# A decoder layer on one core: the expert input's norm weight applied in a scaled copy, its token scale multiplied by ScalarE, and products moved in TensorE's order

## The chip, the cores and the metric

One core of one Trainium2 chip runs the whole kernel as one launch. The metric is device time in microseconds (us), the median of repeated runs.

## The reference, cut to what matters

Four rows (sequences) of 1024 tokens and 256 features go through a selective-scan block, a cross attention and a mixture of eight experts, each after a layer norm and with a residual sum. The change touches the input of the experts:

```python
xc = x.astype(jnp.bfloat16)
xf = xc.astype(jnp.float32)
rms = jnp.mean(xf * xf, axis=-1, keepdims=True)
normed = (xf * jax.lax.rsqrt(rms + EPS) * norm_weight).astype(jnp.bfloat16)
nf = normed.astype(jnp.float32)
logits = jnp.einsum('bsh,eh->bse', nf, gate_weight.astype(jnp.float32)) + gate_bias
p1 = jnp.einsum('bsh,eoh->bseo', nf, mlp1_weight.astype(jnp.float32)) + mlp1_bias
```

`normed` has a factor for each token (the root of the mean square) and a weight for each feature, and is rounded to bf16 once, after both.

## The kernel before, in words

The engines' programs are written out by hand, one block for each engine, and meet at semaphores. The four rows run as a pipeline. In a loop (`loop(b, bp)`) the sixteen states of the selective scan of row b pass through VectorE (scan, sums), ScalarE (decay), GpSimd (products) and TensorE (transposes), and the experts of row bp = b - 1 run in the same turns. Between two loops stands a stage (`between`, once for each of rows 1, 2 and 3; here stages 1, 2 and 3): it ends the scan of row r = b - 1 (`Y`, `O`), runs its cross attention (`T2`, `Q`, `PT`, `V`), its last norm, the experts' input (`N`) and the routing (`G`, `CT`), and opens row b: convolution taps, `B`, `C`, the eight step products S0 to S7 (`S`, 128x512 each, with a softplus of three ScalarE instructions and a VectorE step behind each), the first scans, and the norm of row b + 1 (`TN`), which stage 3 lacks. After the last row a stage does the same for one row alone (`phases` with no row to open).

Work on a PSUM bank is a job, named by kind, tile and half of the tokens. `between_jobs` lists them in TensorE's order, `between_banks` gives each its bank; a job waits until the job before it on its bank has been taken out, by ScalarE (`act_between`) or VectorE (`dve_between`), each in its order.

The experts' input, before: VectorE multiplies `xc16` (bf16) by the token's `rstd` and by `norm_w`, broadcast to all partitions, in one instruction for each of 8 tiles of 128x256 (`expert_input`, L1620 to L1624), and writes `nf` in bf16; TensorE transposes it, eight transposes a half (`job_n`, L2353); ScalarE copies a half of 128x1024 bf16 from PSUM to `nfT` (`experts_in`, L1108). GpSimd makes `rstd` by a power (`norm_scale`, L794), first of each half of this row, later of the next row's first norm.

`ZL` are two groups of sixteen 128x128 products (`job_zl`, L2281), left over from the loop before, for the gate of the row to be opened; ScalarE keeps them (`keep_left`, L1076) and SP stores them to HBM (L602). They exist in stages 2 and 3. The z group (`z_product`, L2471; in stages 1 and 2) is the first of the same kind for the next row; it is the last work but one of a stage on TensorE, between the down products of an expert (L2431) and a last up product. ScalarE must keep its result (`keep_z`, L1340) before it goes on to the loop.

## Time and profile before

| what | us |
|---|---|
| median of 3 runs | 1512.31 |
| lowest, highest | 1512.23, 1516.82 |
| the profiled execution | 1520.43 |
| its span on the core | 1518.3 |
| stage 1, 2, 3 | from 286, 637, 981 to 414, 759, 1102 |
| the stage after the last row | ends by 1416 |

The profile is of one execution, with every instruction's start and length on each engine. Engines are PE (TensorE; PEld its weight loads), DVE (VectorE), ACT (ScalarE), POOL (GpSimd) and SP, which only issues transfers. A timeline row tells the start, the length, the engine, the line of the code, what is written from what, how many instructions were merged, and in brackets how long the engine was idle before it and whose instruction ended that. An f32 product shows as two records each; a transpose of 128x128 as one or two.

### The profile page before, as it was taken

Reading aid. Unit: us, or ns where it says so; the run is one execution under the profiler, and the core shown is the slowest. Engines: PE = TensorE matmul, PEld = TensorE weight load, DVE = VectorE, ACT = ScalarE, POOL = GpSimd, SP = SyncE. Lnnn points to the kernel's source line nnn. Section 1 sums busy time; section 2 is a strip of 40 time slices with the busy share of each in tenths; the row PEclk is TensorE's granted clock in tenths of the full one; section 3 lists DMA queues with packets and bytes.
Section 4 is the critical chain, followed back from the end, with each engine's and each line's share of the span. In section 5 each row is a group of like instructions: output and inputs, shape, how many; then the busy total and the mean of one; then the engine's idle time right before and its main releaser. Section 6 shows DMA issues by size and latency. Waiting matters only on the chain. (4 is left out here: it accounts for less than half of the span.)

```text
span 1518.3 us, 22645 instructions
## 1 busy us (share of the span) xinstructions
PE 1224.9 (81%) x6134; PEld 857.8 (56%) x6134; DVE 1332.0 (88%) x1744; ACT 999.1 (66%) x1467; POOL 950.8 (63%) x522
## 2 busy tenths in 40 slices
PE   5978887689788888898788878899677777786897
PEld 2446664574455555684455555685355555575465
DVE  5479999888799999999799999999899999974687
ACT  5755555346877877836887877837677767722554
POOL 1379899505689979614698988724698988731000
PEclk9989998699799999999899999999789878887799
DMA  8112230411121212422121322512111112210111
GB/s 259 64 63 59 80 98 28 170 54 58 57 70 58 81 63 79 164 80 72 43 84 55 83 64 69 173 53 71 64 42 60 44 56 69 84 52 28 53 60 55
DMA packets 87884, 114.66 MB, mean 76 GB/s; under 512 B 9708, under 2 KB 62837, under 8 KB 87806
## 3 DMA queue, kind: packets, MB, share of 16 engines
q1 hardware_dynamic: 83708, 110.99, 23.1%
q10 hardware_dynamic: 4098, 2.74, 0.6%
q8 instruction: 36, 0.59, 0.2%
q14 instruction: 42, 0.34, 0.1%
HBM read 88.98 MB, written 24.73 MB: 75 GB/s over the span
## 5 line engine op out<-in xcount | busy, mean ns | idle before, releaser
L1823 DVE TENSOR_TENSOR_SCAN work<-ps,work 128x1024 f32<-128x1024 f32 x192 | 438.7, 2286 | 34.0 <-ACT ps L1295 31.9
L2416 PE MATMUL ps<-ident,work 128*128 128x128 f32 x1536 | 299.7, 317 | 164.9 <-DVE stage L1871 52.8
L1295 ACT ACTIVATE ps<-dt,a_neg 128x1024 f32<-128x1024 f32 x256 | 285.0, 1116 | 125.0 <-DVE work L1823 84.4
L2416 PEld LDWEIGHTS ps<-ident,work 128*128 128x128 f32 x1536 | 191.7, 158 | 289.7 <-DVE stage L1871 113.8
L884 POOL TENSOR_TENSOR work<-dtu,b_bc 128x1024 f32<-128x1024 f32 x124 | 289.7, 2367 | 45.0 <-PE ps L2416 43.9
L1871 DVE SCALAR_TENSOR_TENSOR stage<-ps,c_tok,stage 128x512 f32<-128x512 f32 x360 | 255.5, 736 | 13.1 <-PE ps L2416 11.2
L2438 PE MATMUL ps<-w,work 128*128 (+1 forms) x1024 | 250.6, 390 | 3.0 <-DVE work L2005 1.8
L2438 PEld LDWEIGHTS ps<-w,work 128*128 128x128 f32 x1024 | 195.9, 195 | 41.2 <-issue 3.4
L2388 PE MATMUL ps<-nfT,w 128*128 128x512 bf16 x512 | 164.5, 417 | 27.1 <-DVE work L1941 15.4
L884 POOL TENSOR_TENSOR work<-dtu,w_out 128x1024 f32<-128x1024 f32 x64 | 149.3, 2354 | 42.5 <-PE ps L2416 42.5
L903 POOL TENSOR_TENSOR stage<-stage,work 128x512 f32<-128x512 f32 x120 | 150.2, 1275 | 40.5 <-ACT work L1318 40.5
L799 POOL TENSOR_TENSOR rstd<-ve,minus_half 128x4 f32<-128x4 f32 x28 | 32.4, 1162 | 188.0 <-DVE ve L1512 182.3
L884 POOL TENSOR_TENSOR xt<-dtu,w_out 128x1024 f32<-128x1024 f32 x64 | 149.6, 2358 | 0.0
L1823 DVE TENSOR_TENSOR_SCAN xt<-ps,xt 128x1024 f32<-128x1024 f32 x64 | 146.3, 2286 | 3.6 <-ACT ps L1295 3.6
L893 POOL TENSOR_TENSOR work<-work,wbc 128x1024 f32<-128x1024 f32 x48 | 113.1, 2357 | 25.9 <-DMA wbc<-combine_rows 20.3
L2104 PE MATMUL ps<-xc,w_dt 128*128 128x512 f32 x256 | 114.7, 604 | 3.9 <-DVE dt L1579 3.9
L2416 PE MATMUL ps<-ident,xt 128*128 128x128 f32 x512 | 109.1, 299 | 0.0
L2098 PE MATMUL ps<-xnT,w_in 128*128 128x128 f32 (+1 forms) x768 | 96.8, 279 | 12.2 <-DVE stage L1871 12.2
L2098 PEld LDWEIGHTS ps<-xnT,w_in 128*128 128x128 f32 x768 | 91.4, 193 | 25.7 <-issue 11.9
L1318 ACT ACTIVATE work<-ps,c_tok 128x512 f32<-128x512 f32 x128 | 83.0, 684 | 23.0 <-PE ps L2416 22.1
L2388 PEld LDWEIGHTS ps<-nfT,w 128*128 (+1 forms) x512 | 49.5, 102 | 83.3 <-issue 51.1
L2104 PEld LDWEIGHTS ps<-xc,w_dt 128*128 128x128 f32 x256 | 48.2, 192 | 63.7 <-issue 56.5
(191 smaller groups left out, 1923.4 us busy)
## 6 DMA issues: line engine op xcount, KB each, us to landing
b_bc<-b_rows SPq DMA_DIRECT2D x32, 512.0 KB, 4.7
w_out<-b_rows SPq DMA_DIRECT2D x32, 512.0 KB, 4.6
wbc<-combine_rows SPq DMA_DIRECT2D x64, 256.0 KB, 4.0
work<-z_rows SPq DMA_DIRECT2D x8, 1024.0 KB, 7.3
dtu<-conv_rows SPq DMA_DIRECT2D x12, 512.0 KB, 6.4
conv_rows<-mix SPq DMA_DIRECT2D x20, 256.0 KB, 2.7
stage<-in_x SPq DMA_DIRECT2D x8, 512.0 KB, 6.2
z_rows<-mix SPq DMA_DIRECT2D x16, 256.0 KB, 2.7
```

The costliest lines, as they stand in the source:

```text
L884: pool.tensor_tensor(slot(par, d), dtu[:, d, :], b_bcs[par], ALU.mult).then_inc(dbu_ready, 1)
L893: pool.tensor_tensor(ex_a, ex_a, wbc[:, 1 - par:2 - par, :].broadcast_to([P, 2, HALF]), ALU.mult).then_inc(aw_ready, 1)
L903: pool.tensor_tensor(stage[:, e, :], stage[:, e, :], evicted[:, e, :], ALU.add).then_inc(evict_added, 1)
L1295: act.activation(decay_in(d, alone, opening), dt[:, d, :], ACT.Exp, scale=a_neg[:, bass.ds(it * 2 + (d * N + hf * (N // 2) + par), 1)]).th ...
L1318: act.activation(evicted[:, e, :], ps[:, e % HT_BANKS, :], ACT.Copy, scale=c_tok[:, e, bass.ds(n, 1)]).then_inc(evict_ready, 1)
L1823: dve.tensor_tensor_scan(h, decays, h, 0.0, ALU.mult, ALU.add).then_inc(scan_done, 1)
L1871: dve.scalar_tensor_tensor(stage[:, a, :], ps[:, a % HT_BANKS, :], c_tok[:, a, bass.ds(n, 1)], stage[:, a, :], ALU.mult, ALU.add).then_inc ...
L2098: mm = pe.matmul(bank[:, d * P:(d + 1) * P], w_in[:, k, gate * DI + d * P:gate * DI + (d + 1) * P], xnT[:, k, tokens], start=(k == 0), sto ...
L2104: mm = pe.matmul(bank, left, right, start=(n == 0), stop=(n == len(pairs) - 1))
L2388: mm = pe.matmul(ps[:, GATE_BANK + g, :], w1[:, bass.ds(wcol + k * 2 * I, P)], nfT[:, k, hf * HALF:(hf + 1) * HALF], start=(k == 0), stop= ...
L2416: mm = pe.transpose(ps[:, a % HT_BANKS, d * P:(d + 1) * P], slot(par, d)[:, a * P:(a + 1) * P], ident[:, :])
L2438: mm = pe.matmul(ps[:, 6 + a // 2, (a % 2) * D:(a % 2 + 1) * D], ex_a[:, j, a * P:(a + 1) * P], w2[:, bass.ds(col + j * D, D)], start=Fals ...
```

## The change

The experts' input is split. ScalarE multiplies the eight tiles by `rstd` alone and writes f32 into `xn_c` (half of `stage`); TensorE transposes in f32, two jobs a half instead of one; ScalarE's copies, four of 128x512 instead of two of 128x1024, take `norm_w` as a scale for each partition, since features are now on partitions, and round to bf16. `norm_w` is loaded as 2 values a partition instead of 256. The two ZL groups move on TensorE: the first behind the last down products, the second between the two halves of `N`; ScalarE's copies and SP's stores move with them. The z group moves ahead of the down products. Banks change: S6 from 1 to 2, the halves of `N` on 2 and 3 both, ZL on 5 and 7. VectorE's statistics and shift of the next row's second half move behind the second scan, and GpSimd's power for them behind its third state product. The second copy pair comes after softplus 3.

The diff, cut to its core:

```diff
-        norm_w = sb("norm_w", [P, D])
+        norm_w = sb("norm_w", [P, DK])
...
-        between_jobs = ([("ZL", 0, 0)] + tiles_of("Y", 0) + [("ZL", 1, 0)] + tiles_of("Y", 1) + both("O") + tiles_of("T2", 0) +
+        between_jobs = (both("Y") + both("O") + tiles_of("T2", 0) + [("ZL", 0, 0)] +
...
-                        [("N", 0, c) for c in halves] + steps[4:5] + [("G", 0, 0)] + steps[5:] + [("TN", 0, 0), ("C", 0, 0)] +
+                        both("N")[0:2] + [("ZL", 1, 0)] + both("N")[2:4] + steps[4:5] + [("G", 0, 0)] + steps[5:] + [("TN", 0, 0), ("C", 0, 0)] +
...
-        between_banks = {("ZL", 0, 0): 2, ("ZL", 1, 0): 5, **dict(zip(both("Y"), (4, 5, 3, 4, 1, 3, 0, 4))),
+        between_banks = {("ZL", 0, 0): 5, ("ZL", 1, 0): 7, **dict(zip(both("Y"), (4, 5, 3, 4, 1, 3, 0, 4))),
...
-                         **dict(zip(steps, (0, 2, 6, 0, 1, 6, 1, 3))), ("N", 0, 0): 2, ("N", 0, 1): 3, ("G", 0, 0): 3,
+                         **dict(zip(steps, (0, 2, 6, 0, 1, 6, 2, 3))), **dict(zip(both("N"), (2, 3, 2, 3))), ("G", 0, 0): 3,
...
-            sp.dma_start(norm_w[:, :], t["norm_w"].partition_broadcast(P)).then_inc(w_late, 16)
+            sp.dma_start(norm_w[:, :], t["norm_w"].rearrange("(k p) -> p k", p=P),
+                         allow_slow_non_contiguous=True).then_inc(w_late, 16)
...
                 step_input(ph, 2)
-                if n_row is not None:
-                    norm_scale(0, n_row, 1)
                 step_input(ph, 3)
                 first_product(b, 1)
                 step_input(ph, 4)
                 step_input(ph, 5)
                 first_product(b, 2)
+                if n_row is not None:
+                    norm_scale(0, n_row, 1)
...
+                def expert_input(c):
+                    act.wait_ge(rstd_ready[3], r * NH + c + 1)
+                    for a in range(c * TH, (c + 1) * TH):
+                        act.activation(xn_c[:, a, :], xc16[:, a, :], ACT.Copy, scale=rstd[:, a:a + 1]
+                                       ).then_inc(nf_ready, 1)
...
                 def experts_in(c):
-                    job = ("N", 0, c)
-                    ph.wait_mm(act, job)
-                    act.activation(nfT[:, :, c * HALF:(c + 1) * HALF],
-                                   ph.bank(job).bitcast(BF16).rearrange("p (k t) -> p k t", k=DK), ACT.Copy
-                                   ).then_inc(act_freed, 1)
+
+                    act.wait_ge(w_late, 7 * 16)
+                    for job in tiles_of("N", c):
+                        ph.wait_mm(act, job)
+                        act.activation(nfT[:, job[1], c * HALF:(c + 1) * HALF], ph.bank(job), ACT.Copy,
+                                       scale=norm_w[:, job[1]:job[1] + 1]).then_inc(act_freed, 1)
...
                     for k in range(DK):
                         keep_tile(("T2", k, 0), xcT)
+                    if r > 0:
+                        keep_left(0)
                     first_tap(1)
                     first_tap(2)
...
                     sum_squares(1)
+                    expert_input(0)
                     softplus(1)
+                    expert_input(1)
                     softplus(2)
...
                     experts_in(0)
+                    if r > 0:
+                        keep_left(1)
+                    softplus(3)
                     experts_in(1)
-                    softplus(3)
                     softplus(4)
...
-                def expert_input(c):
-                    dve.wait_ge(rstd_ready[3], r * NH + c + 1)
-                    for a in range(c * TH, (c + 1) * TH):
-                        dve.scalar_tensor_tensor(nf[:, a, :], xc16[:, a, :], rstd[:, a:a + 1], norm_w[:, :],
-                                                 ALU.mult, ALU.mult).then_inc(nf_ready, 1)
...
                     step(0)
-                    expert_input(0)
                     mean_square(1)
...
                     step(1)
-                    expert_input(1)
                     step(2)
-                    if n_row is not None:
-                        norm_stats(ph, 0, xn_a, 1, n_row)
                     opening_scan(0)
...
                     step(5)
                     opening_scan(1)
+                    if n_row is not None:
+                        norm_stats(ph, 0, xn_a, 1, n_row)
                     step(6)
                     last_input(6)
                     take_c()
+                    if n_row is not None:
+                        row_shift(n_row, 1)
                     step(7)
...
-                do(ph, "N", 0, 0)
-                do(ph, "N", 0, 1)
+                do_all(ph, tiles_of("N", 0))
+                if r > 0:
+                    do(ph, "ZL", 1, 0)
+                do_all(ph, tiles_of("N", 1))
...
-                new.down(0, 0, 1, (0,))
                 if n_row is not None:
                     new.z_product(0, 0, 1)
+                new.down(0, 0, 1, (0,))
                 new.up(0, 0, 1, 1, 1)
...
             def job_n(ph, r, b, job):
                 c = job[2]
                 pe.wait_ge(nf_ready, r * TT + (c + 1) * TH)
-                ph.wait_bank(pe, job)
-                bank = ph.bank(job).bitcast(BF16)
-                for k in range(DK):
-                    for a in range(TH):
-                        mm = pe.transpose(bank[:, (k * TH + a) * P:(k * TH + a + 1) * P],
-                                          nf[:, c * TH + a, k * P:(k + 1) * P], ident16[:, :])
-                mm.then_inc(mm_ready, 1)
+                transposes(ph, job, xn_c, ident)
```

How the order of instructions changes, as the built programs list it (the line of the code, the operation, what is written from what, the shape, and how many follow each other; the two programs number their lines apart). First ScalarE in the step stretch of stage 2, from the second sum of squares on. L1058, L1061 and L1064 are a softplus, L1295 is the first scan's decay, L1111 copies the transposed halves. Before:

```order
L1101 ACTIVATE work,ssq<-xc 128x256 x4
L1058 ACTIVATE work<-ps,shift 128x512
L1061 ACTIVATE work<-work,shift 128x512
L1064 ACTIVATE work<-work 128x512
L1058 ACTIVATE work<-ps,shift 128x512
L1061 ACTIVATE work<-work,shift 128x512
L1064 ACTIVATE work<-work 128x512
L1295 ACTIVATE ps<-dt,a_neg 128x1024
L1111 ACTIVATE nfT<-ps 128x2x512 x2
L1058 ACTIVATE work<-ps,shift 128x512
```

With the change (L1061, L1064, L1067 the softplus, L1110 the scalings, L1309 the decay, L1122 the scaled copies, L1083 the second ZL copy), from the first scalings on:

```order
L1110 ACTIVATE stage<-xc,rstd 128x256 x4
L1061 ACTIVATE work<-ps,shift 128x512
L1064 ACTIVATE work<-work,shift 128x512
L1067 ACTIVATE work<-work 128x512
L1110 ACTIVATE stage<-xc,rstd 128x256 x4
...
L1309 ACTIVATE ps<-dt,a_neg 128x1024
L1122 ACTIVATE nfT<-ps,norm_w 128x512 x2
L1083 ACTIVATE work<-ps 128x512
L1061 ACTIVATE work<-ps,shift 128x512
L1064 ACTIVATE work<-work,shift 128x512
L1067 ACTIVATE work<-work 128x512
L1122 ACTIVATE nfT<-ps,norm_w 128x512 x2
```

Four scalings stand ahead of softplus 1 and four ahead of softplus 2; the ZL copy and softplus 3 stand between the two pairs of copies.

TensorE in the same stretch: `w_dt` marks the step products (four instructions each), L2360 and later L2116 the transposes of the experts' input, `xnT,w_in` the ZL group. Before:

```order
L2334 MATMUL ps<-xc,w_x 32x256 x16
L2104 MATMUL ps<-xc,w_dt 128x512 x16
L2360 MATMUL ps<-ident,work 128x128 x16
L2104 MATMUL ps<-xc,w_dt 128x512 x4
L2104 MATMUL ps<-gate_w,nfT 128x8 x16
L2104 MATMUL ps<-xc,w_dt 128x512 x12
```

With the change:

```order
L2337 MATMUL ps<-xc,w_x 32x256 x16
L2108 MATMUL ps<-xc,w_dt 128x512 x16
L2116 MATMUL ps<-ident,stage 128x128 x8
L2102 MATMUL ps<-xnT,w_in 128x128 x8
L2116 MATMUL ps<-ident,stage 128x128 x8
L2108 MATMUL ps<-xc,w_dt 128x512 x4
L2108 MATMUL ps<-gate_w,nfT 128x8 x16
L2108 MATMUL ps<-xc,w_dt 128x512 x12
```

The second ZL group now parts the two halves.

Last, TensorE at the end of stages 1 and 2, where `bias` is the experts' bias product, `w,work` the down products and `xnT,w_in` the z group. Before:

```order
L2388 MATMUL ps<-nfT,w 128x512 x2
L2428 MATMUL ps<-bias,rows 128x256 x4
L2388 MATMUL ps<-nfT,w 128x512 x2
L2438 MATMUL ps<-w,work 128x256 x4
L2098 MATMUL ps<-xnT,w_in 128x128 x8
L2388 MATMUL ps<-nfT,w 128x512 x2
```

With the change:

```order
L2385 MATMUL ps<-nfT,w 128x512 x2
L2425 MATMUL ps<-bias,rows 128x256 x4
L2385 MATMUL ps<-nfT,w 128x512 x2
L2102 MATMUL ps<-xnT,w_in 128x128 x8
L2435 MATMUL ps<-w,work 128x256 x4
L2385 MATMUL ps<-nfT,w 128x512 x2
```

The z group and the down products change places.

## Rows read from the trace of the kernel before

**Rows 1.** Page, busy us by engine, share of the span, instructions.

```profile
PE 1224.9 (81%) x6134; PEld 857.8 (56%) x6134; DVE 1332.0 (88%) x1744; ACT 999.1 (66%) x1467; POOL 950.8 (63%) x522
```

**Rows 2.** Busy us by engine (instructions) in the step stretch of stage 2; clock; DMA.

```profile
698.00:731.00 33.00, 25.52 (x96) 11.85 (x94) 29.10 (x73) 25.37 (x45) 20.39 (x14) 1.00 0.19 51
```

**Rows 3.** Timeline of VectorE, stage 2: second weight-and-scale batch, statistics, S7's step.

```profile
704.21 4.76 DVE L1623 SCALAR_TENSOR_TENSOR work<-xc,rstd,norm_w 128x256 bf16<-128x256 bf16 x4
...
709.56 1.39 DVE L1507 BATCH_NORM_STATS2 work<-stage 128x6 f32<-128x256 f32 x4
...
711.62 0.17 DVE L1512 TENSOR_SCALAR work<-work 128x4 f32<-128x4 f32 x1
...
728.48 0.75 DVE L1579 SCALAR_TENSOR_TENSOR dt<-ps,chan,work 128x512 f32<-128x512 f32 x1 [1.19 <-ACT work L1064]
```

**Rows 4.** Timeline of TensorE in the step stretches of stages 2, 1 and 3.

```profile
706.03 0.61 PE L2360 MATMUL ps<-ident,work 128*128 128x128 bf16 x8
709.03 0.62 PE L2360 MATMUL ps<-ident,work 128*128 128x128 bf16 x8 [2.39 <-DVE work L1623]
...
712.98 0.55 PE L2104 MATMUL ps<-gate_w,nfT 128*128 128x8 bf16 x16
...
719.17 7.13 PE L2104 MATMUL ps<-xc,w_dt 128*128 128x512 f32 x16 [2.11 <-DVE dt L1579]
...
359.45 0.61 PE L2360 MATMUL ps<-ident,work 128*128 128x128 bf16 x8
...
362.92 5.35 PE L2104 MATMUL ps<-xc,w_dt 128*128 128x512 f32 x8
...
372.99 7.13 PE L2104 MATMUL ps<-xc,w_dt 128*128 128x512 f32 x16 [0.81 <-DVE dt L1579]
...
1050.05 0.61 PE L2360 MATMUL ps<-ident,work 128*128 128x128 bf16 x8
...
1060.42 7.13 PE L2104 MATMUL ps<-xc,w_dt 128*128 128x512 f32 x16 [0.95 <-DVE dt L1579]
```

**Rows 5.** Groups by line: count | busy us, mean ns of one | idle before.

```profile
L1318 ACT ACTIVATE work<-ps,c_tok 128x512 f32<-128x512 f32 x128 | 83.0, 684 | 23.0 <-PE ps L2416 22.1
...
L1623 DVE SCALAR_TENSOR_TENSOR work<-xc,rstd,norm_w 128x256 bf16<-128x256 bf16 x32 | 25.7, 863 | 1.3 <-POOL rstd L799 1.3
...
L1101 ACT ACTIVATE work<-xc 128x256 bf16<-128x256 bf16 x32 | 12.8, 403 | 10.2 <-DVE xc L1519 10.2
...
L1111 ACT ACTIVATE nfT<-ps 128x1024 bf16<-128x1024 bf16 x8 | 8.2, 1024 | 10.5 <-PE ps L2360 10.5
...
L1036 ACT ACTIVATE stage<-stage,work,rstd 128x256 f32<-128x256 f32 x16 | 8.1, 586 | 0.0
```

**Rows 6.** Timeline of ScalarE, stage 2: softplus 1 and 2 begin, first decay.

```profile
699.53 0.67 ACT L1058 ACTIVATE work<-ps,shift 128x512 f32<-128x512 f32 x1
...
702.79 0.69 ACT L1058 ACTIVATE work<-ps,shift 128x512 f32<-128x512 f32 x1 [1.18 <-PE ps L2104]
...
704.80 1.10 ACT L1295 ACTIVATE ps<-dt,a_neg 128x1024 f32<-128x1024 f32 x1
```

**Rows 7.** Timelines at the front of stage 2: VectorE, TensorE, ScalarE.

```profile
639.69 1.41 DVE L1871 SCALAR_TENSOR_TENSOR stage<-ps,c_tok,stage 128x512 f32<-128x512 f32 x2 [1.53 <-PE ps L2416]
...
669.32 1.09 PE L2112 MATMUL ps<-ident,stage 128*128 128x128 f32 x8 [1.42 <-DVE stage L1519]
...
670.02 1.08 ACT L1085 ACTIVATE dt<-ps 128x512 f32<-128x512 f32 x2 [3.15 <-PE ps L2112]
```

**Rows 8.** End of stage 2: TensorE, ScalarE, VectorE; then VectorE in stage 1.

```profile
752.24 3.54 PE L2438 MATMUL ps<-w,work 128*128 128x256 f32 x8 [0.50 <-POOL work L893]
755.58 2.12 PE L2098 MATMUL ps<-xnT,w_in 128*128 128x128 f32 x16
...
757.83 0.60 ACT L1345 ACTIVATE mix<-ps 128x512 f32<-128x512 f32 x1 [3.27 <-PE ps L2098]
...
759.56 2.29 DVE L1823 TENSOR_TENSOR_SCAN work<-ps,work 128x1024 f32<-128x1024 f32 x1 [4.18 <-ACT ps L1295]
...
414.98 2.29 DVE L1823 TENSOR_TENSOR_SCAN work<-ps,work 128x1024 f32<-128x1024 f32 x1 [4.31 <-ACT ps L1295]
```

**Rows 9.** Timeline of VectorE in the stage after the last row.

```profile
1399.34 1.67 DVE L1623 SCALAR_TENSOR_TENSOR work<-xc,rstd,norm_w 128x256 bf16<-128x256 bf16 x4 [1.12 <-POOL rstd L799]
```

More of the change, by code:

```diff
@@ L152, in decoder_layer @@
         square = work[:, 4096:5120].bitcast(BF16).rearrange("p (a d) -> p a d", a=TT)
-        nf = work[:, 5120:6144].bitcast(BF16).rearrange("p (a d) -> p a d", a=TT)
         o = [8192]
@@ L601, in phases, with store_left @@
                                  ).then_inc(kv_loaded, 16)
-                if b is not None and b > 1:
-                    for i in Z_LEFT:
-                        ph.wait_taken(sp, ("ZL", i, 0))
-                        sp.dma_start(zd[b % 2][:, :, i * HALF:i * HALF + P],
-                                     evicted[:, i, :].rearrange("p (d t) -> p d t", d=CT)).then_inc(open_stored, 16)
+                left = b is not None and b > 1
+                def store_left(i):
+                    ph.wait_taken(sp, ("ZL", i, 0))
+                    sp.dma_start(zd[b % 2][:, :, Z_LEFT[i] * HALF:Z_LEFT[i] * HALF + P],
+                                 evicted[:, i, :].rearrange("p (d t) -> p d t", d=CT)).then_inc(open_stored, 16)
                 if r is not None and n is not None:
@@ L622, in phases @@
                                  k_rowd[bass.ds(r, 1), :].partition_broadcast(P)).then_inc(key_bias_loaded, 16)
+                if left:
+                    store_left(0)
                 if b is not None:
@@ L640, in phases @@
                     load_b(b, 0, 0, 1)
-                if b is not None and b > 1:
+                if left:
+                    store_left(1)
                     wait_apart(sp, out_ready, (b - 2) * 2 + 2)
@@ L1173, in phases @@
                     for c in halves:
+                        expert_input(c)
+                    for c in halves:
                         experts_in(c)
@@ L1787, in phases @@
                     route_ranks(ph)
-                    if n_row is not None:
-                        row_shift(n_row, 1)
                     step(5)
                     opening_scan(1)
+                    if n_row is not None:
+                        norm_stats(ph, 0, xn_a, 1, n_row)
                     step(6)
```

21 lines of the change are left out of this document (5 added, 16 removed).

## Prediction

> **What bounds the kernel now.** I read the page's table of engines first [rows 1]: VectorE is busy 88% of the span, TensorE 81%, ScalarE 66%, GpSimd 63%. VectorE is fullest, but that is a mean over stages with different limits. The long state loops, which the change leaves as they are, keep it full. So I read the four places that are touched: the three stages between two batch rows, and the stage after the last row. I call the stretch in which TensorE makes the eight step products S0 to S7 the step stretch. In the second stage it runs from 698 to 731 us; VectorE is busy 29.1 of 33.0 us there and ScalarE 25.4 [rows 2]. The timeline shows what paces it: VectorE's second batch of four weight-and-scale instructions takes 4.76 us [rows 3]; TensorE waits 2.39 us for that batch and then 2.11 for a VectorE step that is queued behind it [rows 4]. At the stretch's other end VectorE waits 1.19 us for a softplus of ScalarE before S7's step [rows 3]. So three engines share the bound, and what is taken from one must not land on the path of the next.
>
> **The sum.** The profiled execution took 1520.43 us (span 1518.3, the rest around it); the median of the runs shown is 1512.31, 8.1 lower. I work out differences on the profile and put them on the median.
>
> **1. Front of a stage (stages 2 and 3): zero.** Two groups of sixteen small products, which make left-over gate tokens (ZL), leave the head of the queue. VectorE's 1.53 us wait for the transposes behind the first group ends sooner [rows 7], and everything up to the output products starts about 1.2 earlier. But the first group now stands after the last down products, about 2.0 long, and TensorE's wait there is only 1.42 [rows 7]. ScalarE, in order, now waits for that group (until about 667.9) before its copy and two convolution taps, 2.2 to 2.4 together by the 1.10 of a decay of the same size [rows 6]; so the copies of the second transposed half start at 670.9 instead of 670.02 [rows 7]. The score products behind them use the banks that they free and end where they did. So -1.2 and +1.2: I take 0, between -1.2 and +1.0. The stores of the tokens move with them on SP: the load of the next row's input no longer stands behind them, and the store of finished rows, now behind the second one, is needed only after the routing weights exist.
>
> **2. The step stretch: -3.3 in all.** It loses eight VectorE instructions and gains eight scalings on ScalarE; two ScalarE copies of 1.02 [rows 5] become four of half the size with a scale; sixteen bf16 transposes (0.61 a half [rows 4]) become f32 ones (1.09 a half [rows 7]). A scaling has no row before. Its bounds are a Square of the same tile, 0.40, and an Identity with two pointer operands, 0.585 [rows 5]. One pointer makes a 128x512 copy 0.08 longer (0.684 [rows 5] against 0.60 [rows 8]), so I take 0.49, nearest the middle, and 0.40 of the queue, as neighbours overlap by some 0.09: 1.6 a half. A scaled copy then takes 0.60 of the queue.
> Stage 2, ScalarE: the squares end at 699.53 [rows 6]. First scaling to 701.1, softplus 1 (2.0, as from 702.79 to 704.80 [rows 6]) to 703.2, second scaling to 704.8, softplus 2 to 706.9, decay (1.10) to 708.0, two copies to 709.1, the ZL copy to 709.65, softplus 3 to 711.65, two copies to 712.85. TensorE: S3 ends at 706.03; first half 0.95, ZL group 2.0, then the second half, whose banks are free at 709.1: S4 starts at 709.65. S4 to S7 at 3.55 each (7.13 for two [rows 4]) and 0.45 for the gate (0.55 with its overlap [rows 4]), whose wait is met at 712.85, end at 724.3 against 726.30 (719.17 + 7.13): -2.0. Softplus 7 then ends at 726.5. VectorE has also taken the next row's second statistics, 2.2 (709.56 to 711.79 [rows 3]), which moved from before the first scan to behind the second; S7's step starts at 726.95 against 728.48 [rows 3], so -1.5 is passed on. GpSimd's power for these statistics moves past four step inputs and two products and ends at 726.2, before it is needed.
> Stage 1 has no ZL group. S3 ends at 359.45 [rows 4]; the second half waits for ScalarE to free its banks until 361.9, and S4 starts at 362.9 as now. But its products then took 5.35, at a lower clock [rows 4]; at 3.55 the chain ends at 377.55 against 380.12: -2.6, of which -2.4 passes on.
> Stage 3 had little to wait for (0.95 before S6 [rows 4]): S3 ends at 1050.05, the two halves and the ZL group take until 1053.7, S7 ends at 1068.35 against 1067.55: +0.8, of which +0.6 passes on. Sum -2.4 - 1.5 + 0.6 = -3.3. With scalings at 0.585 and no overlap each stage loses 1.5 more: +1.2. At 0.31 of the queue (a Square's) each gains 0.7 more: -5.5.
> The banks deserve a look. In a stage both halves use banks 2 and 3, and by the walk above the second half waits 1.5 for them in stage 1, 0.1 in stage 2 and nothing in stage 3. The Trainium skill, Perfetto Trace Analysis, section Matmuls, says that independent groups should rotate through different banks, so that emptying one overlaps the next; that speaks against this choice, and with four banks the sum would be 1.6 better.
>
> **3. The z group ahead of the down products (stages 1 and 2): -4.5.** At the end of a stage the z group (2.12) stands behind down products that start after a 0.50 wait for GpSimd and take 3.54; ScalarE waits 3.27 for the group, and VectorE 4.18 for the decay that ScalarE makes next [rows 8]. In stage 1 VectorE waits 4.31 there [rows 8]. With the group first, ScalarE can go on at 754.55 (757.83 - 3.27): decay and scan come at most 3.3 earlier. What is late next: the down products and the last linear product behind the group end where they did, and ScalarE's evictions wait for them, so VectorE's first sum after the scan gains 2.4 in stage 2 and 2.1 in stage 1. Sum -4.5. Between -2.5, if the group runs as slowly as the down products did (their 3.54), and -6.6, all of ScalarE's wait twice.
>
> **4. The last row and the start: zero.** VectorE's 1.67 for a half [rows 9] becomes 1.6 on ScalarE; the f32 transposes and smaller copies add about 1, and VectorE's second mean square no longer stands behind its first batch (the wait of 1.12 [rows 9]). The weight's load, now 256 single values, lands under VectorE's convolution taps, like the loads ahead of it on the queue; without that cover it would delay the first routing by its landing time.
>
> Total -3.3 - 4.5 = **-7.8**: 1512.6 for the profiled execution, **1504.5** on the median.
>
> **Rivals.**
> *The swap alone.* ScalarE's added work eats the step stretch's gain. For: a softplus already ends VectorE's last wait [rows 3]. Against: ScalarE has 7.6 idle there [rows 2]. -4.5: 1507.8.
> *The step stretch alone.* GpSimd's weighing or the evictions take the place of the z wait. -3.3: 1509.0.
> *VectorE is the bound throughout*, and all its removed work comes off: 25.7 us [rows 5], 1486.6. Against: TensorE's chain stays 14.65 long from S4 on. The Trainium skill, Perfetto Trace Analysis, section Identifying the Most-Contended Engine, says to optimize the engine of highest occupancy first; by that rule this would be the result.
> *Slower: ScalarE becomes the path of the step stretch.* Each scaling stands in its in-order queue ahead of a softplus on which a VectorE step waits. It gets 3.2 of scalings and 0.5 of copies more in a stage, 0.6 more for ZL in two: 12.3. If its idle time lies only where it waits for products, all of it comes out: +12.3 - 4.5 = +7.8, 1520.1. It decides from three quarters of the addition on the path. Against it is the walk of stage 2, where softplus 3 isn't later because the second copies now follow it.
>
> **How the numbers follow.** Forecast 0.55, swap alone 0.18, step stretch alone 0.10, slower 0.09, VectorE throughout 0.04, nothing moved 0.04. Low end: -5.5 - 6.6 - 1.2 = -13.3, 1499. High end: +1.2 - 2.5 = -1.3, 1511. A measurement here tells about 0.3% (4.5 us) from no change. Faster by more holds the forecast but for its weak end, half of the swap alone, and VectorE throughout: 0.66. Slower 0.09, within 0.25.
>
> **What would show it.** Right: in the step stretch no wait of 2 us of TensorE for VectorE; S7's end earlier by 2.6 and 2.0 and later by 0.8; scalings of 0.49; VectorE's wait for the decay after the z group about 2 shorter. Wrong: a ScalarE queue without gaps through the stretch, f32 halves that wait for the scalings, step products at a lower clock, or the scan at the loop's start held as long as before by another engine.

## The result and the profile after

The changed kernel takes 1508.56 us (median of 18 runs, 1503.08 to 1513.17) against 1512.99 for the kernel before, run beside it: a ratio of 0.9958, 95% interval 0.9945 to 0.9970, so 4.5 to 8.3 us faster (6.4 by the ratio; the two medians are 4.4 apart). The profiled execution took 1507.32 us (span 1505.5), 13.1 below the profiled one of before; about half of that is the two executions, not the two kernels, as shown below.

The page's table of engines, busy us by engine, answers to [rows 1]:

```profile
PE 1214.9 (81%) x6134; PEld 851.1 (57%) x6134; DVE 1308.8 (87%) x1712; ACT 1011.3 (67%) x1507; POOL 949.1 (63%) x522
```

VectorE has lost 23.2 us of work, ScalarE gained 12.2. The groups by line (count | busy, mean ns of one) show what the new instructions cost, to be held against [rows 5]:

```profile
L1110 ACT ACTIVATE stage<-xc,rstd 128x256 f32<-128x256 bf16 x32 | 13.4, 492 | 0.0
L1122 ACT ACTIVATE nfT<-ps,norm_w 128x512 bf16<-128x512 f32 x16 | 10.1, 673 | 0.3 <-PE ps L2116 0.2
```

A scaling takes 492 ns (0.49 forecast), a scaled copy 673. The step stretch of stage 2, in the windows view (busy us by engine and instructions, then the clock), against [rows 2]:

```profile
690.14:723.14 33.00, 30.00 (x116) 15.92 (x115) 23.74 (x72) 30.13 (x57) 21.14 (x15) 0.99 0.27 88
```

VectorE falls from 29.1 to 23.7 of 33, ScalarE rises from 25.4 to 30.1. The two windows don't lie alike: the one of [rows 2] starts 5.8 us behind S0 (692.19) and ends 4.7 behind S7, this one starts 3.3 behind S0. In 33 us from S0 on, VectorE falls from 30.24 to 23.52 and ScalarE rises from 23.93 to 29.25, so the reading stands. TensorE's timeline there, against [rows 4]:

```profile
686.89 14.00 PE L2108 MATMUL ps<-xc,w_dt 128*128 128x512 f32 x32
700.73 1.04 PE L2116 MATMUL ps<-ident,stage 128*128 128x128 f32 x8
701.60 1.95 PE L2102 MATMUL ps<-xnT,w_in 128*128 128x128 f32 x16
703.38 1.07 PE L2116 MATMUL ps<-ident,stage 128*128 128x128 f32 x8
704.29 3.60 PE L2108 MATMUL ps<-xc,w_dt 128*128 128x512 f32 x8
707.73 0.54 PE L2108 MATMUL ps<-gate_w,nfT 128*128 128x8 bf16 x16
708.13 10.55 PE L2108 MATMUL ps<-xc,w_dt 128*128 128x512 f32 x24
718.51 0.60 PE L2116 MATMUL ps<-ident,stage 128*128 128x128 f32 x4
718.95 0.38 PE L2347 MATMUL ps<-ident,work 128*128 128x128 f32 x2
722.33 1.09 PE L2116 MATMUL ps<-ident,stage 128*128 128x128 f32 x4 [3.00 <-DVE dt L1593]
```

Not one wait is left between S0 at 686.89 and the end of S7 at 718.7: the waits of 2.39 and 2.11 for VectorE are gone, the ZL group (701.60; eight products, two records each) parts the halves, and S4 starts 17.40 after S0 (17.30 before). The next wait is the 3.00 behind S7. ScalarE's timeline in the same place:

```profile
694.23 1.69 ACT L1110 ACTIVATE stage<-xc,rstd 128x256 f32<-128x256 bf16 x4
695.83 0.67 ACT L1061 ACTIVATE work<-ps,shift 128x512 f32<-128x512 f32 x1
...
697.82 1.69 ACT L1110 ACTIVATE stage<-xc,rstd 128x256 f32<-128x256 bf16 x4
...
702.44 1.24 ACT L1122 ACTIVATE nfT<-ps,norm_w 128x512 bf16<-128x512 f32 x2
703.64 0.60 ACT L1083 ACTIVATE work<-ps 128x512 f32<-128x512 f32 x1
...
706.14 1.25 ACT L1122 ACTIVATE nfT<-ps,norm_w 128x512 bf16<-128x512 f32 x2
707.93 0.69 ACT L1061 ACTIVATE work<-ps,shift 128x512 f32<-128x512 f32 x1 [0.54 <-PE ps L2108]
```

From the scalings at 694.23 to the second copies at 706.14 no idle time is printed: ScalarE's queue is full there. VectorE, against [rows 3] and [rows 8]:

```profile
701.53 0.75 DVE L1593 SCALAR_TENSOR_TENSOR dt<-ps,chan,work 128x512 f32<-128x512 f32 x1 [2.83 <-ACT work L1067]
...
721.44 0.74 DVE L1593 SCALAR_TENSOR_TENSOR dt<-ps,chan,work 128x512 f32<-128x512 f32 x1
...
749.42 2.29 DVE L1827 TENSOR_TENSOR_SCAN work<-ps,work 128x1024 f32<-128x1024 f32 x1 [0.82 <-ACT ps L1309]
```

S7's step has lost its wait for the softplus; another, of 2.83, stands ahead of S2's step, and the loop's decay is waited for 0.82 us instead of 4.18. At the front of stage 2, TensorE and ScalarE, against [rows 7]:

```profile
640.11 1.97 PE L2116 MATMUL ps<-ident,stage 128*128 128x128 f32 x16 [1.74 <-DVE stage L1875]
...
660.53 1.95 PE L2102 MATMUL ps<-xnT,w_in 128*128 128x128 f32 x16
...
666.02 2.87 PE L2108 MATMUL ps<-kq,dt 128*128 128x154 f32 x20 [1.08 <-issue]
...
662.58 0.60 ACT L1083 ACTIVATE work<-ps 128x512 f32<-128x512 f32 x1 [4.65 <-PE ps L2102]
...
665.34 1.07 ACT L1088 ACTIVATE dt<-ps 128x512 f32<-128x512 f32 x2
```

TensorE waits 1.74 for VectorE at 640.11, in the very place where the second ZL group stood. The first group at its new place (660.53) makes ScalarE wait 4.65, the copies of the second half come at 665.34, and the score products behind them wait 1.08. The view names no engine for that wait ("issue"); it ends about when the first of these two copies does.

Parts of a stage can be read from the starts of VectorE's scans and of S0: the **front**, from the loop's last scan to S0; the **step part**, from S0 to the fourth scan of the new row; the **end**, from there to the seventeenth. In us, all from the timelines of one execution each, with the ratios of the timed runs (stage 1's front is 61.2 or 62.5 and stage 3's end 58.7 to 61.4 in every kernel, without a pattern):

| kernel | ratio (95% interval) | front 2, 3 | step part 1, 2, 3 | end 1, 2 |
|---|---|---|---|---|
| before | | 58.40, 58.40 | 40.31, 39.91, 37.15 | 60.37, 58.78 |
| before again | 1.0002 (0.9981-1.0022) | 58.40, 58.41 | 40.31, 39.94, 37.16 | 60.22, 58.86 |
| change | 0.9958 (0.9945-0.9970) | 59.00, 58.74 | 37.93, 38.48, 37.58 | 55.80, 55.37 |
| swap only | 0.9994 (0.9976-1.0013) | 58.40, 58.41 | 40.32, 39.94, 37.15 | 58.83, 58.85 |
| input only | 0.9952 (0.9935-0.9969) | 58.67, 58.40 | 37.72, 37.72, 37.61 | 56.82, 59.98 |
| input and swap | 0.9930 (0.9905-0.9955) | 58.66, 58.40 | 37.71, 37.71, 37.59 | 55.41, 56.50 |
| change, no swap | 1.0003 (0.9985-1.0021) | 59.00, 58.74 | 37.95, 38.48, 37.59 | 56.52, 58.54 |
| change, ZL old | 0.9957 (0.9941-0.9972) | 58.66, 58.39 | 37.93, 37.91, 37.59 | 55.35, 56.43 |
| change, statistics old | 0.9946 (0.9927-0.9964) | 59.00, 58.74 | 37.70, 37.70, 37.59 | 55.39, 56.48 |
| change, four banks | 1.0004 (0.9990-1.0018) | 58.99, 58.74 | 36.95, 39.31, 38.38 | 58.82, 58.86 |
| change, ZL in waits | 0.9933 (0.9909-0.9956) | 57.61, 57.34 | 37.92, 37.92, 37.59 | 55.36, 56.16 |
| all three | 0.9909 (0.9884-0.9934) | 57.61, 57.34 | 37.71, 37.71, 37.59 | 55.50, 56.00 |
| all three, no swap | 0.9962 (0.9947-0.9978) | 57.60, 57.35 | 37.72, 37.71, 37.59 | 56.81, 60.61 |
| before, waits filled in part | 1.0006 (0.9987-1.0025) | 58.40, 58.39 | 42.02, 39.95, 37.16 | 58.63, 58.43 |

Fronts (stage 1's aside) and step parts repeat to 0.05 between kernels that are alike there; the ends do not.

### The profile page after: what moved, and what is told of

The parts are those of the page before. It is cut to its first block and busy times, and to the rows that moved or that the text cites. A ratio compares the mean times of both kernels' runs of the same rounds, so it can differ in the third digit from the quotient of the medians.

```text
span 1505.5 us, 22669 instructions
## 1 busy us (share of the span) xinstructions
PE 1214.9 (81%) x6134; PEld 851.1 (57%) x6134; DVE 1308.8 (87%) x1712; ACT 1011.3 (67%) x1507; POOL 949.1 (63%) x522
## 3 DMA queue, kind: packets, MB, share of 16 engines
q1 hardware_dynamic: 83836, 110.86, 23.2%
## 5 line engine op out<-in xcount | busy, mean ns | idle before, releaser
L1309 ACT ACTIVATE ps<-dt,a_neg 128x1024 f32<-128x1024 f32 x256 | 284.9, 1116 | 124.3 <-DVE work L1827 82.0
L2435 PE MATMUL ps<-w,work 128*128 (+1 forms) x1024 | 245.4, 384 | 5.4 <-POOL work L896 3.4
L2435 PEld LDWEIGHTS ps<-w,work 128*128 128x128 f32 x1024 | 192.2, 192 | 41.6 <-issue 6.5
L802 POOL TENSOR_TENSOR rstd<-ve,minus_half 128x4 f32<-128x4 f32 x28 | 32.4, 1161 | 187.0 <-DVE ve L1526 185.4
L2116 PE MATMUL ps<-ident,stage 128*128 128x128 f32 x304 | 47.3, 309 | 49.2 <-ACT stage L1039 16.8
```

What stands on the lines that cost most here:

```text
L1309: act.activation(decay_in(d, alone, opening), dt[:, d, :], ACT.Exp, scale=a_neg[:, bass.ds(it * 2 + (d * N + hf * (N // 2) + par), 1)]).th ...
L2435: mm = pe.matmul(ps[:, 6 + a // 2, (a % 2) * D:(a % 2 + 1) * D], ex_a[:, j, a * P:(a + 1) * P], w2[:, bass.ds(col + j * D, D)], start=Fals ...
```

## The experiments

Every ratio is against the kernel before, run beside it on the same chip.

**The kernel before, once more** (no edit).

> The kernel before, unchanged, once more: how far do two executions differ, and where? In the trace shown first, the down products at the end of stages 1, 2 and 3 took 3.62, 3.54 and 3.78 us at a lower granted clock, in the trace of the change 1.89, 1.89 and 1.99. Theory: that is the granted clock of the one execution and not the order of the instructions; then they come at about 1.9 in at least one stage here, VectorE's wait for the loop's first decay is there about 1.7 shorter than 4.2 to 4.3, and the time stays within 0.3% of the kernel before. Rival: they take 3.5 to 3.8 in all three stages again, so the low clock belongs to this order of instructions, and moving it is part of what the change gains.

The time is the same, 1.0002. The down products of stage 1 take 3.59, those of stage 2 3.58, as the rival says; those of stage 3 take 1.89 instead of 3.78, and its end is 58.68 instead of 60.26, as the theory says. The profiled execution took 1517.99 us beside a median of 1515.12, as the first one (1520.43) stood above its own: the traces of before show slower executions than the median.

**The swap alone** (an edit of the kernel before):

```diff
-                new.down(0, 0, 1, (0,))
                 if n_row is not None:
                     new.z_product(0, 0, 1)
+                new.down(0, 0, 1, (0,))
```

> The kernel before with only the z group put ahead of the down products (stages 1 and 2). Theory of the prediction: -4.5 us, about 1508; VectorE's wait for the loop's first decay falls from 4.2 to 4.3 by 2.1 or more in both stages, and the step stretches stay as they are (a TensorE wait of about 2.4 between the two halves). Rival 1: with the down products at the higher clock (1.9 instead of 3.5) the wait before was only some 2.5 in most executions, and the swap is worth 1.6 to 1.9 in each stage, -3.3 to -3.8 in all. Rival 2: GpSimd's weighing or the evictions hold the sums behind the scan, nothing comes off: 0.

0.9994: by the interval between 3.6 faster and 2.0 slower, so the -4.5 forecast for it is excluded. TensorE's timeline at the end of stage 1 and of stage 2 tells why:

```profile
406.16 3.62 PE L2098 MATMUL ps<-xnT,w_in 128*128 128x128 f32 x16
409.57 2.17 PE L2438 MATMUL ps<-w,work 128*128 128x256 f32 x8
...
750.51 3.62 PE L2098 MATMUL ps<-xnT,w_in 128*128 128x128 f32 x16
753.92 2.37 PE L2438 MATMUL ps<-w,work 128*128 128x256 f32 x8
```

The z group takes 3.62 where it took 2.20 and 2.12 behind the down products: it has moved into a stretch at the lower clock (0.55 granted from 398.85 to 408.85), and the down products behind it get the rest. VectorE still waits 2.31 for the decay in stage 1, whose end is 1.4 to 1.5 shorter. In stage 2 the low stretch itself is longer than in before: the bias products ahead of the z group take 3.78, where both traces of before have 1.99. The wait ahead of the loop's scan there is 2.06, for GpSimd and no longer for the decay, and the end is 58.85, as long as before. The timed runs show the lower clock too: the mean granted clock of the 12 runs is 0.9185, that of the kernel before beside them 0.9239. By the 6.9 us that go with 0.01 of the clock in the runs of the change (last section) that is an estimated 3.7 us, about as much as the swap was to save.

**The change without the swap** (the same lines the other way):

```diff
-                if n_row is not None:
-                    new.z_product(0, 0, 1)
                 new.down(0, 0, 1, (0,))
+                if n_row is not None:
+                    new.z_product(0, 0, 1)
```

> The changed kernel with the z group behind the down products again. Theory of the prediction: the step stretch's share alone is left, -3.3 us against the kernel before, about 1509; VectorE waits 2.5 to 4.3 for the loop's first decay in stages 1 and 2 again. If the swap were all that the change gains: 0 against the kernel before. If the swap adds nothing beside the rest: the time of the changed kernel, -4.4 to -6.4.

1.0003 (2.3 faster to 3.2 slower): without the swap nothing is left, and the -3.3 forecast for it lies outside, though the step parts are as short as in the change. **The input part alone** (of the change's diff the hunks on `expert_input`, `experts_in`, `job_n`, `norm_w`, the banks of S6 and N, and softplus 3; ZL, z group and statistics stay):

```diff
-                        [("N", 0, c) for c in halves] + steps[4:5] +
+                        both("N") + steps[4:5] +
...
-                         **dict(zip(steps, (0, 2, 6, 0, 1, 6, 1, 3))), ("N", 0, 0): 2, ("N", 0, 1): 3, ("G", 0, 0): 3,
+                         **dict(zip(steps, (0, 2, 6, 0, 1, 6, 2, 3))), **dict(zip(both("N"), (2, 3, 2, 3))), ("G", 0, 0): 3,
...
                     sum_squares(1)
+                    expert_input(0)
                     softplus(1)
+                    expert_input(1)
```

> The kernel before with the expert input's part alone: scaling by ScalarE, f32 transposes on banks 2, 3, 2, 3, scaled copies, softplus 3 ahead of the second copies. ZL groups, z group and the next row's statistics stay at their old places. Theory: in stage 1 S4 to S7 end about 2 earlier as in the changed kernel; in stages 2 and 3 no ZL group parts the halves, so TensorE's second half waits 1 to 1.5 for its banks and S4 starts about 0.5 to 1 earlier than in the changed kernel; the statistics ahead of the first scan take 2.2 on VectorE where it now waits 2.8 for softplus 2, so they cost little. -3 to -6 us, about 1507 to 1510. Rival, ScalarE as the path: 0 or slower, by up to +7.8. If the ZL move were needed for the gain (the halves wait for ScalarE): about -2.

0.9952, 7.3 us: alone it gains as much as the whole change. Its step parts are 2.59, 2.19 shorter and 0.46 longer, 4.3 in all, and stage 1's end is 3.5 shorter and stage 2's 1.2 longer though nothing there was touched. **Input and swap** together (that kernel with the first diff of this section on top):

> The kernel before with the expert input's part and the z group ahead of the down products; ZL groups and statistics at their old places. With the run of the input part alone (-7.3) it prices the swap where the step stretch is short. Theory: beside the shorter step stretch the swap gains 1 to 3 in each of stages 1 and 2's ends (56.8 and 60.0 without it, 55.4 and 56.5 with it in other runs): -9 to -12 against the kernel before. Rival: as in the run of the swap alone, the z group falls into a stretch at the lower granted clock and it adds nothing: -7.

0.9930. Against the input part alone the swap is worth 3.3 here, with intervals that overlap; between the change and the change without it 6.8; between the kernel with all three (below) with and without the swap 8.0. Alone it was worth 0.9, not told from nothing. The parts do not add.

**The ZL groups back** at the head of the stage:

```diff
-        between_jobs = (both("Y") + both("O") + tiles_of("T2", 0) + [("ZL", 0, 0)] +
+        between_jobs = ([("ZL", 0, 0)] + tiles_of("Y", 0) + [("ZL", 1, 0)] + tiles_of("Y", 1) + both("O") + tiles_of("T2", 0) +
...
-                        both("N")[0:2] + [("ZL", 1, 0)] + both("N")[2:4] + steps[4:5] +
+                        both("N") + steps[4:5] +
```

> The changed kernel with both ZL groups, their copies and stores back at the head of the stage. In the trace of the change the front of a stage (last scan of the loop to the first step product) is 0.60 longer in stage 2 and 0.34 in stage 3 than before, and the step stretch (first step product to the fourth first scan) 1.43 shorter in stage 2 and 0.43 longer in stage 3. Theory: the move costs the front 0.3 to 0.6 a stage and TensorE up to 0.8 between the halves; with the old places the fronts are those of the kernel before (58.4) and the step stretches of stages 2 and 3 shorter by 0 to 0.8: 1 to 2 us faster than the changed kernel. Rival: the old place ahead of the first Y transposes is on the path, the fronts are longer than in the changed kernel and the time 1 to 2 us above it.

Fronts 58.66 and 58.39: the move had cost 0.34 in each. Stage 2's step part is 0.57 shorter. Together that is 1.25 us, less than the time's interval tells: 0.9957, so the 1 to 2 us expected are not shown. **The statistics back** ahead of the first scan:

```diff
                     step(2)
+                    if n_row is not None:
+                        norm_stats(ph, 0, xn_a, 1, n_row)
                     opening_scan(0)
```

> The changed kernel with the next row's second statistics and shift back ahead of the first scan, and GpSimd's power for them ahead of the fourth step input. Theory: VectorE waits 2.83 for softplus 2 there in the changed kernel, so statistics of 2.2 stand in that wait and the step stretches of stages 1 and 2 (37.9 and 38.5) become 0.2 to 0.8 shorter, as VectorE has less between the second scan and S7's step; the time within 1 us of the changed kernel. Rival: the first scan comes 2 later and all behind it, step stretches 1 to 2 longer.

The step parts of stages 1 and 2 are 0.23 and 0.78 shorter; 0.9946, within the intervals the time of the change. The old place lay in VectorE's 2.83 wait for a softplus. **The ZL groups in TensorE's waits**:

```diff
-        between_jobs = (both("Y") + both("O") + tiles_of("T2", 0) + [("ZL", 0, 0)] +
+        between_jobs = (tiles_of("Y", 0) + [("ZL", 0, 0)] + tiles_of("Y", 1) + both("O") + tiles_of("T2", 0) +
...
-                        both("N")[0:2] + [("ZL", 1, 0)] + both("N")[2:4] + steps[4:5] + [("G", 0, 0)] + steps[5:] + [("TN", 0, 0), ("C", 0, 0)] +
+                        both("N") + steps[4:5] + [("G", 0, 0)] + steps[5:] + [("TN", 0, 0), ("C", 0, 0), ("ZL", 1, 0)] +
```

> The changed kernel with the ZL groups in waits of TensorE: the first between the halves of Y, where TensorE waits 1.74 for VectorE in the trace of the change, the second behind C, where it waits 3.0 (stage 2) and 7.5 (stage 3) for VectorE. Theory: the fronts of stages 2 and 3 become 1.0 to 1.6 shorter (59.0 and 58.7 now), the step stretches 0 to 0.9 shorter by what ScalarE leaves, and the copy of the second group costs ScalarE 0.5 at its end: 2 to 4 us faster than the changed kernel, if the granted clock at the stage ends stays. Rival: VectorE and ScalarE hold both places anyway, the fronts stay at 59.0 and 58.7: no difference.

```profile
636.93 1.98 PE L2102 MATMUL ps<-xnT,w_in 128*128 128x128 f32 x16
638.84 1.97 PE L2116 MATMUL ps<-ident,stage 128*128 128x128 f32 x16
...
716.29 0.38 PE L2347 MATMUL ps<-ident,work 128*128 128x128 f32 x2
717.36 2.05 PE L2102 MATMUL ps<-xnT,w_in 128*128 128x128 f32 x16 [0.69 <-DVE dt L1593]
719.25 0.60 PE L2116 MATMUL ps<-ident,stage 128*128 128x128 f32 x4
```

Both groups now stand where TensorE waited, and the transposes behind the first start without a wait. The fronts are 1.39 and 1.40 shorter than in the change; 0.9933, 3.8 us better than the change, with intervals that just overlap. Stage 2's step part is 0.56 shorter as well. **All three** (that kernel with the diff on the statistics), and the same **without the swap** (with the diff on the swap undone):

> The changed kernel with the ZL groups in TensorE's waits and the next row's statistics at their old place. Theory: fronts 57.6 and 57.3 in stages 2 and 3, step stretches 37.7, 37.7, 37.6, stage ends as in the changed kernel: 0.5 to 1.5 us faster than the run with the ZL groups in waits alone, -11 to -12 against the kernel before, about 1503. Rival: the second group's copy and the statistics meet in ScalarE's and VectorE's queues ahead of S7's step, no gain beside the ZL groups' alone (-10).

> The same with the z group behind the down products again. Theory: 2 to 6 us slower than the run with the swap, all of it in the ends of stages 1 and 2, where VectorE waits again for the decay behind the z group. Rival: no difference, as in the run of the swap alone.

0.9909, median 1502.35: faster than both kernels, its interval (up to 0.9934) below that of the change. That is 13.8 us, more than the 11 to 12 expected. Without the swap 0.9962: 8.0 us slower where 2 to 6 were expected, 5.9 of it in the ends of the two traces.

**Four banks** for the halves of N:

```diff
-                         **dict(zip(steps, (0, 2, 6, 0, 1, 6, 2, 3))), **dict(zip(both("N"), (2, 3, 2, 3))), ("G", 0, 0): 3,
+                         **dict(zip(steps, (0, 2, 6, 0, 2, 6, 1, 3))), **dict(zip(both("N"), (2, 3, 1, 7))), ("G", 0, 0): 3,
```

> The changed kernel with the halves of N on four banks: N on 2, 3, 1, 7 for 2, 3, 2, 3, the second ZL group on 6, S4 on 2, S6 on 1. Theory, by the rows of the kernels so far: step stretches are 37.6 to 37.9 whether a ZL group stands between the halves or not, so ScalarE (29.7 to 30.1 of 33 us busy there) is the limit and TensorE's 1.49 wait for the banks in stage 1 is hidden: step stretches within 0.3 of the changed kernel's 37.9, 38.5, 37.6, time that of the changed kernel within 1 us. Rival, the rule that independent groups should rotate through banks, as the prediction priced it: 1.6 us better, 1.5 of it in stage 1's step stretch.

TensorE at the second half in stage 1 of the change, then at the second ZL group in stage 2 with four banks:

```profile
362.90 1.21 PE L2116 MATMUL ps<-ident,stage 128*128 128x128 f32 x8 [1.49 <-ACT nfT L1122]
...
701.28 2.05 PE L2102 MATMUL ps<-xnT,w_in 128*128 128x128 f32 x16 [0.57 <-DVE dt L1593]
```

Stage 1's step part is 0.98 shorter, so both my expectation for it (within 0.3) and the rival's 1.5 miss. The other two are 0.8 longer, where the ZL group, moved from bank 7 to 6 to make room, now waits 0.57 for S2's step. The ends of stages 1 and 2 are 3.0 and 3.5 longer, and the whole gain is gone: 1.0004. So the run shows what four banks save in stage 1, but is no clean test of the banks in the others. **TensorE's waits of before, filled in part** with work that nobody reads:

```diff
                 do(ph, "N", 0, 0)
+                fill(7, 8 if n_row is not None else 3)
                 do(ph, "N", 0, 1)
...
+                fill(7, 3)
                 do_all(ph, steps[6:])
...
                 do(ph, "C", 0, 0)
+                fill(2, 8 if n_row is not None else 24)
```

> The kernel before with TensorE's waits in the step stretch filled: transposes of the identity matrix into a bank that nobody reads, 8 between the halves of N (3 in stage 3), 3 behind S5, 8 behind C (24 in stage 3), at about 0.22 each. Nothing of the computation changes. Theory: the low granted clock at the stage ends (10 us at 1.2 GHz on the bias, down and z products in stages 1 and 2) follows on TensorE's waits of 2 to 3 us in the step stretch, and the dense step stretch is how the change shortens the stage ends: step stretches as before (40.3, 39.9, 37.2) within 0.5, stage ends (fourth first scan to the seventeenth scan: 60.3, 58.8, 59 to 60) shorter by 1 to 4 each, 2 to 6 us faster than before. Rival: the low clock belongs to what comes behind the first scans; the stage ends stay within 1 us, and the time is that of before or up to 2 above.

1.0006: a miss. TensorE in stage 1:

```profile
360.50 0.62 PE L2368 MATMUL ps<-ident,work 128*128 128x128 bf16 x8 [1.53 <-DVE work L1623]
...
371.03 8.83 PE L2104 MATMUL ps<-xc,w_dt 128*128 128x512 f32 x16 [2.17 <-DVE dt L1579]
```

The edit does not fill the waits. Eight transposes take 1.04, not 1.8, and 1.53 of the 2.40 between the halves is left; ahead of S6 TensorE now waits 2.17 in stage 1 (0.81 before) and 1.80 in stage 2 (2.11 before). So the theory, that the waits bring the lower clock on, is not tested by this run. What it shows is that the lower clock moves: in stage 1 it falls on S6 (8.83 with S7, for 7.13) and no longer on S4 (5.35 before); the step part is 1.7 longer. At that stage's end it spares the bias products (1.99) but not the down products (3.45). The ends are 58.6 and 58.4, 1.7 shorter in stage 1 and 0.4 in stage 2.

**What the ends differ by.** The granted clock at the end of stage 1, in windows of before again, the change and the four-bank kernel (the fourth first scan comes at 384.87, 384.46 and 380.54):

```profile
388.90:398.90 10.00, 5.78 (x34) 2.77 (x31) 9.04 (x13) 9.50 (x16) 5.81 (x4) 0.98 0.07 11
398.90:408.90 10.00, 9.63 (x27) 6.57 (x28) 8.33 (x9) 7.31 (x10) 6.32 (x3) 0.53 0.41 151
```

```profile
388.50:398.50 10.00, 5.32 (x32) 2.64 (x30) 9.08 (x13) 9.50 (x16) 5.81 (x4) 0.98 0.08 12
398.50:408.50 10.00, 10.00 (x55) 7.72 (x54) 8.96 (x11) 8.81 (x13) 6.03 (x3) 0.85 0.41 150
```

```profile
385.00:395.00 10.00, 5.82 (x33) 2.75 (x32) 9.19 (x13) 9.50 (x15) 5.83 (x4) 0.99 0.09 14
395.00:405.00 10.00, 10.00 (x35) 7.32 (x36) 8.26 (x9) 6.87 (x10) 6.79 (x3) 0.53 0.40 148
```

Ahead of it TensorE is busy 5.3 to 5.8 of 10 us at a clock of 0.98 or 0.99 in all three. Then it is granted 0.53 for the ten us that hold the bias, down and z products in before and with four banks, and 0.85 in the change, where only some 3 us are at 1.2 GHz, and these lie ahead of the three. The products themselves, in stage 1 of before again and of the change:

```profile
401.76 3.78 PE L2428 MATMUL ps<-bias,rows 8*128 8x256 f32 x8
...
406.30 3.59 PE L2438 MATMUL ps<-w,work 128*128 128x256 f32 x8
409.71 1.96 PE L2098 MATMUL ps<-xnT,w_in 128*128 128x128 f32 x16
```

```profile
401.53 1.99 PE L2425 MATMUL ps<-bias,rows 8*128 8x256 f32 x8
...
403.89 1.95 PE L2102 MATMUL ps<-xnT,w_in 128*128 128x128 f32 x16
405.68 1.89 PE L2435 MATMUL ps<-w,work 128*128 128x256 f32 x8
```

By which of these products the lower clock falls on, the 28 ends of stages 1 and 2 fall into three classes:

| the lower clock falls on | z group last | z group first |
|---|---|---|
| bias products and what follows, about 10 us (bias 3.77 or 3.78) | 60.37, 60.22, 59.98, 60.61 | 58.83, 58.85, 58.82, 58.86 |
| the down or z products, about 3 us (bias 1.99; z 2.97 to 3.36 where it is first) | 58.78, 58.86, 58.54, 58.63, 58.43 | 56.50, 56.43, 56.48 |
| neither down nor z products | 56.52, 56.82, 56.81 | 55.35 to 55.80, 56.00, 56.16 |

None of the six kernels that have the scaled input on two banks and the z group first has the long stretch in an end, and nine of their twelve ends are in the last class; of the eight others six have the long stretch in at least one end. Within a class the swap is worth 1.1 to 1.8, 1.9 to 2.4 and (stage 1, which alone has both orders) 0.7 to 1.5 an end. With the z group first the long stretch costs an end 2.3 to 3.5 us against the other two. So the swap gains at a like clock in every class, and the swap alone lost in stage 2 what it gained, as that end went from the second class to the first. All this is one execution of each kernel (two of before).

## Why the prediction came out as it did

**The total.** -7.8 was forecast, 6.4 is measured (4.5 to 8.3); 1508.56 lies in the range, above the 1504.5. That it comes so near is in part luck: the sum has -3.3 for the step stretch and -4.5 for the swap, where the change without the swap gains nothing that the timed runs tell (1.0003) and the swap beside it 6.8. The range's high end leaves out the +1.0 that part 1 allowed; with it, it would be 1512.

**Part 1, the front, missed**: 0 forecast, 0.60 longer in stage 2 and 0.34 in stage 3. "Everything up to the output products starts about 1.2 earlier" came out as 1.04 (649.00 is 15.21 behind the last scan of before's loop, 642.06 is 14.17 behind that of after). The second group's old place gave nothing when it went: it had covered a wait of 1.74. The step that failed is "end where they did": the score products wait 1.08 now, and that wait ends about when the first copy of the second half does; these copies come 1.2 later against the last scan than before. ScalarE's delay behind the moved group was seen and then priced as free. By the kernel with ZL at the old place the move costs 0.34 in each stage; 0.26 more in stage 2 is there without it (58.67 in the input part alone), behind a wait of VectorE of 0.23 that the timeline puts down to no engine.

**Part 2, the step stretch, held**: -2.4, -1.5 and +0.6 were forecast, the step parts moved by -2.38, -1.43 and +0.43. S7's end against S0 moved by -2.7, -2.3 and +0.5 (-2.6, -2.0, +0.8). That S4 of stage 1 would run faster was no luck of one execution: it takes 5.35 in all three traces of the old input without fills, and 3.6 to 3.7 in all ten with the scaled input. What the walk did not ask is what the parts of the edit were worth: without the moved statistics and ZL group it would have been -4.3.
On banks, 1.6 less was forecast, 1.5 of it in stage 1. Stage 1's step part became 0.98 shorter, and the kernel lost its gain (1.0004 with four banks, 0.9958 with two), with a ZL group on a shared bank and the long stretch at both ends. The Trainium skill, Perfetto Trace Analysis, section Matmuls, asks that independent groups rotate through different banks. In stage 1's step part the trace agrees (36.95 against 37.93); over the kernel no run here shows it.

**Part 3, the z group ahead, was right in its mechanism and missed the clock.** The wait for the decay fell by 3.4 (4.18 to 0.82), more than the "about 2" given as a sign. The 2.4 forecast for stage 2 is what the swap is worth in the middle class (1.9 to 2.4), to which that end of before belongs; stage 1 of before is in the first class, where it is worth 1.1 to 1.8 and not the 2.1 forecast. The step that failed is taking the terms from rows of one execution and adding them: the 3.54 of the down products was the lower clock, and which products that falls on changes with the edit. Alone, the swap is worth nothing measurable; in the changed kernel it is worth 6.8 by the timed runs, of which the two traces show 0.7 in stage 1's end (56.52 to 55.80) and 3.2 in stage 2's (58.54 to 55.37). The low bound of that part, -2.5 for a group as slow as the down products, names what happened to the swap alone (3.62 for the group); its interval, 3.6 faster to 2.0 slower, holds it.

**Part 4, the last row, held**: from the last scan to the last instruction on VectorE 190.02 before and 190.11 after. The same stretch spreads from 187.0 to 191.8 over the fourteen traces, so no more than that is shown.

**The rivals.** The swap alone: run, 0.9994. The step stretch alone (1509.0) is near the time, but not the reason: the kernel without the swap shows 1.0003. ScalarE as the path: its queue did fill from the scalings to the second copies, which the prediction gave as a sign of being wrong, and the step parts became shorter all the same. They are 37.6 to 37.9 in the seven kernels that have the scaled input on two banks and not both ZL and the statistics where the change puts them, with a ZL group between the halves or without. That ScalarE alone is the limit there now is not shown: four banks, which take no work from it, made stage 1's step part 36.95. VectorE throughout: 23.2 us less VectorE gave 6.4, and the swap, which takes no work from any engine, is worth 3.3 to 8.0 beside the scaled input. By the Trainium skill, Perfetto Trace Analysis, section Identifying the Most-Contended Engine, the engine of highest occupancy is to be optimized first. The trace does not agree that occupancy told the gain.

**What stays open.** What makes the lower clock last 3 or 10 us at a stage's end is not settled: four banks brought the long stretch back, and the run that was to fill TensorE's waits left up to 2.17 us of them. The change without the swap (1.0003) and the input part alone (0.9952) are 7.7 us apart, with intervals that don't meet; the fronts and step parts show 1.7 of that, the difference of their mean clocks (0.9236 and 0.9268) makes an estimated 2.2 by the 6.9 us for 0.01, and the rest has no cause here. The traces also put the change and the input-and-swap kernel level (the three stages take 462.8 and 463.3 us), where the timed runs have 0.9958 and 0.9930, with intervals that overlap.

## What to carry to other kernels

Price a reorder only together with the clock of the place it goes to: a row's duration belongs to the execution and the stretch, and the same z group took 1.95 or 3.62 us. Before moving work off the head of a queue, look whether it stands in a wait: the best kernel here is the change with the ZL groups and the statistics put into waits that the trace shows. Run the parts alone and together; here one part alone gave nothing, another as much as the whole, and the moves of the ZL groups and of the statistics, which looked free, lengthened fronts and step parts by 1.7 us.

## What the runs showed of the hardware

The time of one and the same kernel spreads over 10 us (the change: 1503.08 at a mean granted clock of 0.929, 1513.09 at 0.918), and over its 18 runs 0.01 of the clock goes with 6.9 us. At the end of stage 1 TensorE is busy 5.3 to 5.8 of 10 us between the first scans in the three traces shown, still at 0.98 or 0.99; the lower clock comes behind that, for about 3 or about 10 us, and in two of the three it holds on while TensorE is busy 9.63 or 10.00 of 10 us. At 2.4 GHz the bias, down and z products of a stage's end take 1.99, 1.89 and 1.95, at 1.2 GHz 3.78, 3.59 and 3.62.
